# Expert weights and tokens loaded ahead of the last sorted runs, and gates split and placed in two parts by four engines

### What is the reference?

```python
x = x + attention(layernorm(x))          # x: 8 x 512 x 128, 16 heads, three attentions mixed by a gate
x = x + ffn(layernorm(x))
# ffn: 4096 tokens, 64 experts, hidden 32
router_scores = softmax(xt @ Wr + br)
order = argsort(-router_scores, axis=0)  # each expert sorts all tokens, in groups of 64
group_score = sorted_vals.reshape(Tq, 64, 64).sum(axis=1)
_, top = top_k(group_score.reshape(-1), Tq * 16)   # the best groups stay, over all experts
fs = where(mask, router_scores, 0); fs = fs / (fs.sum(-1) + 1e-6)
h = silu(xt @ Wup + bup) * (xt @ Wgate + bgate) * fs
out = h @ Wdown + fs @ bdown
```

### Which lines change?

SyncE's loads of the up and gate weights and of the first four batches' tokens move ahead of its wait for the last sorted runs. VectorE makes all of `sortB` first, then the gates of the first chunk and their three parts, then the other gates. The parts of the other chunk are made by ScalarE (casts) and GpSimd (subtractions). SyncE places only the first chunk of the first half (6 copies instead of 24), and ScalarE issues the other 18. TensorE gets four multiplications whose results are not used, started by the parts of the first chunk, and waits for the placed gates in four steps instead of two.

```diff
+        def place(eng, c, half, i):
+
+            for e in range(EXPERTS // SORT):
+                a = half * EXPERTS + e * SORT
+                eng.dma_start(fsel[half][i * SORT:(i + 1) * SORT, e, chunks[c]], fpart[a:a + SORT, i, chunks[c]])\
+                    .then_inc(placed[c][half].sem, 16)
...
+            last = B * NG - 1
+
+            def bring_for_units():
+                sp.wait_ge(pe_sel.sem, pe_sel.at(last, 1))
+                sp.dma_start(wup, w_up).then_inc(ld_up.sem, 16)
+                sp.dma_start(wgt, w_gt).then_inc(ld_up.sem, 16)
+                sp.wait_ge(spilled.sem, 16 * (B - 1))
+                sp.wait_ge(act_tk.sem, act_tk.at(last, TT))
+                sp.dma_start(x2nT[0].rearrange("p (b c) -> p b c", b=NBLK),
+                             x2dram[0:NBLK].rearrange("b p c -> p b c")).then_inc(ld_x2[0].sem, 16)
...
+                if b == B - 1:
+                    bring_for_units()
                 sp.wait_ge(presorted.sem, presorted.at(tb, len(PASSES)))
                 sp.dma_start(sorted_dram[tb], runs[1][:]).then_inc(runs_kept.sem, 16)
 
             sp.wait_ge(score_kept.sem, 16 * (B - 1) + score_kept.base)
             sp.wait_ge(runs_kept.sem, 16 * (B - 1) + runs_kept.base)
...
-            last = B * NG - 1
-            sp.wait_ge(pe_sel.sem, pe_sel.at(last, 1))
-            sp.dma_start(wup, w_up).then_inc(ld_up.sem, 16)
-            sp.dma_start(wgt, w_gt).then_inc(ld_up.sem, 16)
-            sp.wait_ge(spilled.sem, 16 * (B - 1))
-            sp.wait_ge(act_tk.sem, act_tk.at(last, TT))
-            sp.dma_start(x2nT[0].rearrange("p (b c) -> p b c", b=NBLK),
-                         x2dram[0:NBLK].rearrange("b p c -> p b c")).then_inc(ld_x2[0].sem, 16)
...
-            def place(c):
-
-                for i in range(3):
-                    sp.wait_ge(fsplit.sem, 5 * c + 2 * i + 1)
-                    for half in range(HALVES):
-                        for e in range(EXPERTS // SORT):
-                            a = half * EXPERTS + e * SORT
-                            sp.dma_start(fsel[half][i * SORT:(i + 1) * SORT, e, chunks[c]],
-                                         fpart[a:a + SORT, i, chunks[c]]).then_inc(placed[c].sem, 16)
...
-            for c in range(len(chunks)):
-                place(c)
+            for i in range(3):
+                sp.wait_ge(fsplit.sem, 2 * i + 1)
+                place(sp, 0, 0, i)
             for p in range(2, PAIRS):
                 bring(p)
...
+            later = chunks[1]
+            pool.wait_ge(fcast.sem, 1)
+            pool.tensor_tensor(frest[:, later], routed[:, later], fpart[:, 0, later], ALU.subtract)\
+                .then_inc(rest_ready.sem, 1)
+            pool.wait_ge(fcast.sem, 2)
+            pool.wait_ge(rest_ready.sem, 1)
+            pool.tensor_tensor(frest[:, later], frest[:, later], fpart[:, 1, later], ALU.subtract)\
+                .then_inc(rest_ready.sem, 1)
...
+            later = chunks[1]
+            act.wait_ge(routed_ready.sem, 1)
+            act.activation(fpart[:, 0, later], routed[:, later], ACT.Copy).then_inc(fcast.sem, 1)
+            act.wait_ge(fcast.sem, 1)
+            place(act, 1, 0, 0)
+            for i in range(1, 3):
+                act.wait_ge(rest_ready.sem, i)
+                act.activation(fpart[:, i, later], frest[:, later], ACT.Copy).then_inc(fcast.sem, 1)
+                act.wait_ge(fcast.sem, i + 1)
+                place(act, 1, 0, i)
+            act.wait_ge(fsplit.sem, 5)
+            for c in range(len(chunks)):
+                for i in range(3):
+                    place(act, c, 1, i)
...
+            pe.wait_ge(act_silu.sem, UNITS)
+            pe.wait_ge(act_gt.sem, UNITS)
+            for i, count in ((0, 1), (1, 1), (2, 2)):
+                pe.wait_ge(fsplit.sem, 2 * i + 1)
+                for _ in range(count):
+                    pe.matmul(bank(0), ident, wup[:, 0:T], start=True, stop=True)
...
                 if n == 0:
                     pe.wait_ge(ld_sel.sem, 16)
-                    pe.wait_ge(act_silu.sem, UNITS)
-                    pe.wait_ge(act_gt.sem, UNITS)
-                    pe.wait_ge(placed[0].sem, 16 * 12)
+                    pe.wait_ge(placed[0][0].sem, 16 * 6)
                 if n == HT:
-                    pe.wait_ge(placed[1].sem, 16 * 12)
+                    pe.wait_ge(placed[1][0].sem, 16 * 6)
+                if n == NBLK * HT:
+                    pe.wait_ge(placed[0][1].sem, 16 * 6)
+                    pe.wait_ge(placed[1][1].sem, 16 * 6)
...
+            now, later = chunks
             for c in chunks:
                 step(dve.scalar_tensor_tensor(sortB[:, c], sortA[:, c], rs[:, 6:7], equal[:, c], ALU.is_le, ALU.mult))
-                step(dve.scalar_tensor_tensor(routed[:, c], sortB[:, c], low, higher[:, c], ALU.mult, ALU.add))
-            n = 0
-
-            def split(ins):
-                nonlocal n
-                n += 1
-                ins.then_inc(fsplit.sem, 1)
-                dve.wait_ge(fsplit.sem, n)
-
-            for c in chunks:
-                split(dve.tensor_copy(fpart[:, 0, c], routed[:, c]))
-                split(dve.tensor_tensor(frest[:, c], routed[:, c], fpart[:, 0, c], ALU.subtract))
-                split(dve.tensor_copy(fpart[:, 1, c], frest[:, c]))
-                split(dve.tensor_tensor(frest[:, c], frest[:, c], fpart[:, 1, c], ALU.subtract))
-                split(dve.tensor_copy(fpart[:, 2, c], frest[:, c]))
+            step(dve.scalar_tensor_tensor(routed[:, now], sortB[:, now], low, higher[:, now], ALU.mult, ALU.add))
+            dve.tensor_copy(fpart[:, 0, now], routed[:, now]).then_inc(fsplit.sem, 1)
+            dve.wait_ge(fsplit.sem, 1)
+            dve.tensor_tensor(frest[:, now], routed[:, now], fpart[:, 0, now], ALU.subtract).then_inc(fsplit.sem, 1)
+            dve.wait_ge(fsplit.sem, 2)
+            dve.tensor_copy(fpart[:, 1, now], frest[:, now]).then_inc(fsplit.sem, 1)
+            dve.wait_ge(fsplit.sem, 3)
+            dve.tensor_tensor(frest[:, now], frest[:, now], fpart[:, 1, now], ALU.subtract).then_inc(fsplit.sem, 1)
+            dve.wait_ge(fsplit.sem, 4)
+            dve.tensor_copy(fpart[:, 2, now], frest[:, now]).then_inc(fsplit.sem, 1)
+            dve.scalar_tensor_tensor(routed[:, later], sortB[:, later], low, higher[:, later], ALU.mult, ALU.add)\
+                .then_inc(routed_ready.sem, 1)
```

More of the change, by code:

```diff
@@ L351, in build @@
         hidden_back = [flag(f"hidden_back{i}") for i in range(NRING)]
-        fsplit, placed = flag("fsplit"), [flag("placed0"), flag("placed1")]
+        fsplit, fcast, rest_ready = flag("fsplit"), flag("fcast"), flag("rest_ready")
+        placed = [[flag(f"placed{c}{half}") for half in range(HALVES)] for c in range(2)]
         pe_f, h_ready, pe_dn = flag("pe_f"), flag("h_ready"), flag("pe_dn")
```

### Where does the old version spend its time?

The page is one execution under the profiler, slowest core; times in us unless marked ns, Lnnn a source line. Parts: engine busy times, 40 slices in busy tenths (PEclk is TensorE's granted clock), DMA queues, the critical chain, the costliest instruction groups (busy, mean ns, idle before and its releaser), DMA issues.

```text
span 2287.2 us, 44111 instructions
## 1 busy us (share of the span) xinstructions
PE 2134.6 (93%) x15920; PEld 1468.7 (64%) x15920; DVE 1738.7 (76%) x3916; ACT 1341.8 (59%) x3489; POOL 1079.5 (47%) x873
## 2 busy tenths in 40 slices
PE   5799999999999999999999999999999979995899
PEld 3566666666666666667666666666666634442898
DVE  4457768986888688868877887798778749948565
ACT  2466666666666666666666666666666558774000
POOL 1344555545554455545544454455445537875000
PEclk9799999999999999999999999999999989998899
DMA  4000000000000000000000000000000063432775
GB/s 112 1 1 1 1 6 4 2 4 6 4 2 3 6 4 1 4 6 4 1 4 8 1 1 4 8 2 1 4 8 1 2 189 151 173 141 95 240 229 165
DMA packets 35111, 91.41 MB, mean 40 GB/s; under 512 B 6032, under 2 KB 11792, under 8 KB 34640
## 3 DMA queue, kind: packets, MB, share of 16 engines
q1 hardware_dynamic: 21456, 52.94, 7.4%
q10 hardware_dynamic: 13440, 35.66, 3.9%
HBM read 47.43 MB, written 39.58 MB: 38 GB/s over the span
## 4 chain that ended last, share of the span: by engine, by line
PE 56%; DVE 24%; issue 7%; ACT 7%; POOL 3%; DMA 1%; SPq 1%; DVEq 0%; ACTq 0%; POOLq 0%
PE banks L983 11%; PE banks L1001 8%; PE banks L1019 5%; ACT prob L651 5%; PE banks L1348 4%; DVE nmax L1518 4%; PE banks L1276 4%; PE banks L1282 3%; POOL prob L461 3%; PE banks L894 3%; PE banks L898 2%; DVE ra L1401 2%; DVE pTe L1537 2%; PE banks L905 2%; PE banks L944 1%
## 5 line engine op out<-in xcount | busy, mean ns | idle before, releaser
L461 POOL TENSOR_TENSOR prob<-prob,rec 128x768 f32<-128x768 f32 (+3 forms) x480 | 625.0, 1303 | 551.9 <-DVE rec L1527 551.8
L651 ACT ACTIVATE prob<-banks,nmax 128x384 f32<-128x384 f32 (+3 forms) x960 | 507.9, 537 | 213.7 <-DVE nmax L1518 211.3
L1518 DVE TENSOR_REDUCE nmax<-banks 128x2 f32<-128x768 f32 (+3 forms) x512 | 417.1, 815 | 92.1 <-PE banks L983 90.3
L1001 PEld LDWEIGHTS banks<-cst,prob 128*128 128x128 f32 x2496 | 289.2, 141 | 191.0 <-issue 120.4
L1001 PE MATMUL banks<-cst,prob 128*128 128x128 f32 x2496 | 355.6, 274 | 26.3 <-POOL prob L461 24.3
L983 PE MATMUL banks<-k1T,qT 128*128 128x128 f32 (+3 forms) x1024 | 374.7, 448 | 0.0
L983 PE MATMUL banks<-k3T,qT 128*128 128x128 f32 (+3 forms) x1024 | 360.1, 433 | 0.0
L467 POOL TENSOR_TENSOR qk<-ra,rb 128x512 f32<-128x512 f32 x128 | 172.8, 1350 | 197.1 <-DVE rb L1403 197.1
L983 PEld LDWEIGHTS banks<-k3T,qT 128*128 128x128 f32 x1024 | 185.0, 191 | 101.6 <-issue 61.2
L1527 DVE RECIPROCAL rec<-den 128x2 f32<-128x2 f32 x512 | 81.1, 158 | 202.9 <-ACT prob L651 181.5
L651 ACT ACTIVATION_READ_ACCUMULATOR prob<-banks,nmax 128x1 f32 x960 | 195.2, 203 | 0.0
(11 more groups left out here) (295 smaller groups left out, 4082.6 us busy)
## 6 DMA issues: line engine op xcount, KB each, us to landing
hidden_dram<-v ACTq DMA_DIRECT2D x32, 512.0 KB, 2.6
hidden_dram<-pTo ACTq DMA_DIRECT2D x32, 512.0 KB, 2.6
qk<-hidden_dram SPq DMA_DIRECT2D x22, 512.0 KB, 3.9
k3T<-hidden_dram SPq DMA_DIRECT2D x22, 512.0 KB, 3.8
pTo<-hidden_dram SPq DMA_DIRECT2D x20, 512.0 KB, 3.5
x2dram<-attT SPq DMA_DIRECT2D x8, 256.0 KB, 2.0
wide<-in_w_up SPq DMA_DIRECT2D x1, 1024.0 KB, 4.9
wide<-in_w_gt SPq DMA_DIRECT2D x1, 1024.0 KB, 7.0
```

What stands on the lines that cost most here:

```text
L461: pool.tensor_tensor(p, p, rec[:, u % 2].unsqueeze(2).to_broadcast([P, 2, span(u)]), ALU.mult)\
L651: ins = act.activation(probs(u)[:, a], score_tiles(u)[:, a], ACT.Exp, bias=nmax[:, u % 2, a:a + 1], accum_out=den[:, u % 2, a:a + 1])
L1001: mm = pe.transpose(turn_tiles(u)[:, a, tile(kb)], probs(u)[:, a, tile(kb)], ident)
L1518: dve.tensor_reduce(nmax[:, u % 2], score_tiles(u), AX.X, ALU.max, negate=True).then_inc(maxed.sem, 1)
```

### What were the times without the change?

| | |
|---|---|
| median of 3 runs (lowest to highest) | 2289.5 us (2289.44 to 2289.7) |
| the profiled execution's own time, and its span | 2288.99 us, 2287.2 us |
| TensorE, VectorE, ScalarE, GpSimd busy | 93%, 76%, 59%, 47% |
| TensorE busy, 1840 to 1850 us; granted clock | 4.41 of 10 us; 0.66 |
| TensorE busy, 2105 to 2115 us; granted clock | 0.38 of 10 us; 0.50 |
| TensorE busy, 2115 to 2125 us; granted clock | 4.46 of 10 us; 0.50 |
| TensorE busy, 2135 to 2145 us; granted clock | 10.00 of 10 us; 1.00 |
| one up or gate multiplication, full clock, in the chain of waits | 0.86 us |
| one unit of the last loop in its steady state, in the chain | 1.11 us |

### What happened to the run time?

Faster: a run takes 0.8% less time than it did.

The changed kernel takes 2272.3 us (2271.39 to 2274.53), the kernel before 2289.6 us beside it (2289.44 to 2293.6): 17.3 us less, a ratio of 0.992 with a 95% interval of 0.9905 to 0.9935. The profiled execution's own time is 2272.98 us, its span 2270.8 us.

What follows compares the result with a forecast made beforehand. It took TensorE to bound the stretch up to the threshold search, with both its waits for SyncE's transfers on the path to the end; 8 + 11 = 19 us less, minus a little, gave 2271 us, range 2266 to 2278.

Steps and rivals of the forecast that it cites:

- two separate waits: TensorE's waits for SyncE's transfers, at the first expert unit and the last loop's opening: 8 us and 11 us less.
- waits on the second chunk: In the last loop: a little, given no size, taken off the 19 us sum for waits on the second chunk.
- stretch from first copy to loop: Before the last loop: six copies instead of twelve ahead of TensorE, about 5.4 us from first issue to start instead of 9.43.
- The first wait: At the first expert unit: no 6.84 us wait for tokens, so the turn behind it starts 8.0 us sooner.
- The earlier first copy: Before the last loop: VectorE no longer makes 1,536 other gates before the first cast, so the first copy issues 2.70 us earlier.
- The opening of the loop: Last loop's start to fifth unit: about 7 us instead of 11.5 with raised clock and sooner hidden load, 4.5 us less.
- The queue: At the last loop's fifth unit: the hidden load no longer queues behind all 24 copies, counted within the 4.5 us.
- The way to the other side: GpSimd's two subtractions take 16 us each, the seventeenth unit waits until about 2154 us, and the time is about 2290 us.

Runs made afterwards that it cites:

- the gates' part alone: The changed kernel with the early loads of weights and tokens put back behind the last sorted runs; 2282.14 us, ratio 0.9962.

### Why was the prediction right?

It forecast 2271 us from two separate waits of TensorE for SyncE's transfers, 8 us and 11 us; 2272.3 us was measured. The main cause is that both ended earlier: the first by 7.9 us, because the tokens' load no longer stood behind the last sorted runs, and the opening of the last loop by 9.9 us (2.73 + 2.57 + 4.59), because fewer gates and copies stood ahead of TensorE, its clock was full when the loop began and the hidden loads had left the copies' queue. The parts run apart show it. With the early loads alone the kernel took 2281.2 us, 8.8 us less than before, and 7.9 us of that stand where the forecast put them. With the gates' part alone the trace is 10.4 us shorter from the end of the attention on (the time fell by 7.9 us, in runs that scatter by 5.8 us, of which the fastest was traced). The little that the forecast took off for waits on the second chunk did not come; what was missing lay in the stretch from first copy to loop.

**The first wait was sized right.** The step was that the turn behind the first unit would wait for GpSimd's last normalisation instead of the tokens, 8.0 us sooner (7.9 by its own rows, 1848.27 - 1840.35). It came 7.86 us sooner, and the gain went through the threshold search whole, because TensorE bounds that stretch (VectorE waits there up to 31.2 us at a time for its multiplications): the scan stands 6.4 us earlier on the clock, and the attention of that execution had begun 1 us later by itself.

**The earlier first copy was sized right.** VectorE makes the second chunk's gates after the first chunk's parts: 2.70 us forecast, 2.73 us measured.

**The stretch from first copy to loop was sized wrong.** The step was six copies of 4.0 us and 1.4 us of landing, 5.4 us. It took 6.86 us. Issuing the copies took 4.54 us, because VectorE's subtraction between them took 1.63 us where it took 0.69 us before, with a GpSimd product in flight (that this product was the cause is read from the rows, and was not tried by itself); and then the spare multiplications, 6.91 us at the low clock, ended after the copies had landed. Without them the loop began 5.96 us after the first copy.

**The opening of the loop was sized right.** The step was 4.5 us from a raised clock and a hidden load that no longer queues behind 24 copies; it measured 4.59 us. Taking the spare multiplications away showed the clock's share: the opening up to the fifth unit then took 10.40 us instead of 6.88. The other 1.1 us, from 11.47 to 10.40 us at the same low clock, is the hidden load that came sooner. In these traces the spare multiplications cost 0.90 us and gave back 3.52; the medians, 2273.7 us without them and 2272.3 us with them, lie too close to tell apart. The Trainium skill ("TensorE: Matmul & The Clock Gate", The HAM clock gate) says that the array runs at 1.2 GHz by default and at 2.4 GHz once it has been kept busy; the rows agree, 1.73 us for a spare multiplication against 0.86 us for the same size at the full clock.

**The queue weighs more than the prediction said.** It counted the hidden load's place in SyncE's program as part of 4.5 us. With SyncE issuing all 24 copies, everything else as changed, the kernel took 2290.3 us: the fifth unit waited 16.6 us for a load that came after the last copy in program order. In the kernel before, this wait was only 0.88 us: there the loop itself started late and at the low clock, and the load was issued 7.0 us after that start. An earlier start is worth its gain only if the hidden loads leave the copies' queue too. The Trainium skill ("DMA: Bandwidth & Descriptors", Issuing engines are not separate DMA queues) says that starting transfers from several engines saves only the time on the sequencer, usually small against the transfer; here that time was not small: the kernel took 18 us more with SyncE issuing all copies than with ScalarE issuing 18 of them. Of the 20.5 us by which the hidden load was issued later after the first copy, 7.58 us was the issue of the last twelve copies, and nearly all the rest was the issue of six others with the waits for their parts, which stand in the same program.

**The way to the other side did not come.** It was that GpSimd's two subtractions of 1,536 columns would take 16 us each, as slow as its product beside VectorE's scan (5.38 us for 512 columns). They took 3.10 us each; VectorE's scan had ended 14 us before the first of them, and the last of the six copies that the seventeenth unit needs was issued by 2119.10 us; TensorE did not wait for them. With these parts made by VectorE instead, the first down multiplication waited 2.86 us for VectorE, the opening took 4.8 us longer, and the gain was 13.4 us where the whole change gave 17.3.

### What carries over to other kernels?

Where an engine starts transfers in program order, ask of each transfer whose wait it stands behind: a load that needs nothing can be late by the whole length of its queue, and the price shows only when the work ahead of it becomes faster. When several waits lie one after the other, price each from the row that ends it and compare executions from a common event, not from the span's start. Spare work that raises TensorE's clock is worth it only where its end does not come much later than the data; here, in the traces, it ended 0.9 us too late and still won 2.6 us.

### What was not expected of the hardware?

The same small wait can cost a different amount in each execution. After 3.7 us of waiting for the layernorm, TensorE's four transposes took 1.11 or 1.12 us, at the low clock, in five of the seven traces, among them the kernel before and the changed one. They took 0.66 us with the early loads alone and with all parts on VectorE. The changed kernel first, then the early loads alone:

```profile
1860.12 1.11 PE L1065 MATMUL banks<-cst,xn 128*128 128x128 f32 x4 [3.74 <-DVE xn L1431]
...
1861.33 0.66 PE L1042 MATMUL banks<-cst,xn 128*128 128x128 f32 x4 [3.73 <-DVE xn L1400]
```

In those two the stretch from the turn behind the first unit to VectorE's scan took 246.7 us, in the other five 247.5 to 247.9 us. That the moment of the clock's fall makes this difference is read from these rows and was not tried by itself.

VectorE and GpSimd were both slower side by side, as far as the rows show: GpSimd's 512-column product took 5.37 us beside VectorE's scan against 1.27 us in the steady state of the units, and VectorE's 512-column subtraction took 1.63 us beside a GpSimd product against 0.69 us, also where TensorE had no spare multiplications to run.
